# New instruction orders in attention, local attention and scan, with the last two states of each half summed by TensorE one by one

## The chip, the cores and the metric

The kernel runs on one core of a Trainium2 chip, in one launch and in fp32. The metric is the device time in microseconds (us), the median of three runs. The engines are TensorE (PE in the rows, its weight loads PEld), VectorE (DVE), ScalarE (ACT), GpSimd (POOL) and SyncE (SP), which issues the plain DMAs.

## The reference, cut to what matters

Eight sequences of 1024 tokens of width 128 go through four blocks; each adds its result to its input and normalises.

```
x = ln(x + linear_attention(x))          # relu features with decay, 16 heads of 8
x = ln(x + ffn0(x))                      # attention over 8 positions, then top-2 of 16 experts with a capacity
x = ln(x + mamba(x))                     # conv, silu, softplus(delta), selective scan over 16 states, gate
x = ln(x + ternary_ffn(x))               # silu(w1 x) * (w2 x), gelu(h1 .), gelu(h2 .), w3

def step(h, inp):                        # the scan, for each of 256 channels and 16 states
    dA, dBx, Ct = inp
    h = dA * h + dBx
    y = jnp.einsum('bn,bdn->bd', Ct, h)
    return (h, y)
```

## The kernel before

Five stages follow each other, each a block with a barrier at its end.

**Stage A, attention.** One group is one sequence, eight tiles of 128 tokens. A loop takes two groups at a time and each of its steps does both: TensorE turns x (line 258), projects keys and values (263, 267), then queries (273), sums keys by values (277), makes numerators and denominators (284, 286), turns the quotient (292) and projects it (297). VectorE adds biases, divides (228 to 234), adds the residual (242) and normalises (100 to 110), with the root on GpSimd. The four PSUM regions A and B of the two groups are free again only when the sum of line 242 is done (`s_psfree`).

**Stage B, local attention and router.** An order written out by hand for each engine (`TENSOR_B`, `SCALAR_B`, `VECTOR_B`, `GPSIMD_B`): a name with a number, as `AT.4`, is that step for the item as many turns back. GpSimd multiplies queries by keys (385) and weights by values (394), takes the roots (366), and adds H to X (`XA`, 402). VectorE sums the scores, does both softmaxes (495, 497, 501), divides the attention sums (508), adds the residual (518). TensorE sums over keys through the identity, projects and transposes. The scores lie in SBUF; four PSUM pairs go round.

**Routing, scatter and experts** follow (lines 600 to 850). Experts keep TensorE dense.

**Last stage, scan and second FFN.** Eight bodies, one a sequence. A body scans 32 units (two halves of 128 channels, 16 states each) of 1024 steps. For unit u SyncE loads the rows B and C, spread over all partitions, into three buffers each; ScalarE makes dA by exp (1081); VectorE makes the product with B (1203) and the scan (1215) into one of four h buffers; GpSimd multiplies h by C (1408) and, after an odd unit, adds the unit before to it (1414); TensorE adds such a pair to the sum `acc` through the identity (`add_pair`, 1457). GpSimd frees C, and after the add the even h; TensorE frees the odd h. When a half is summed, VectorE gates it (1229). SyncE's queue is in order:

```
for u in range(UNITS):
    if u < UNITS - 2:
        load_b(b, u + 2)
        load_c(b, u + 2)
    elif prep:
        load_b(b + 1, u + 2 - UNITS)
        load_c(b + 1, u + 2 - UNITS)
```

Around the scan a body does the next sequence's preparation and the previous one's FFN, in pieces placed by the lists `TENSOR`, `SCALAR`, `VECTOR`, `GPSIMD` and `SYNC`. In `TENSOR` and `SCALAR` the order is the list itself (`+13` is `add_pair(13)`, `A13` the exp of unit 13, a minus means the body before); the other three say ahead of which unit (`GPSIMD`) or after which (`VECTOR`, `SYNC`) a piece comes. Pieces are: `turn`, `u`, `z`, `bc`, `dt` (projections and convolution), `exp`, `ln`, `one`, `soft` (softplus, its adds on GpSimd), `g0` to `g7` and `mix` (gather and weighted sum of the experts' rows, 1258), `xroot` and `xnorm`, `out`, `T`, `w1`, `w2`, `h1`, `h2`, `w3` (FFN, in two halves a and b of 512 tokens). Two PSUM banks alternate for all of these (`BANK_OF`). Before body 0 the prologue does all of this for sequence 0 and the mix for sequence 1; after body 7 the tail does what is left of the last FFN, half a, then half b.

## Time and profile before

| | us |
|---|---|
| three runs: median (lowest to highest) | 2558.87 (2556.88 to 2560.79) |
| the profiled execution: time | 2553.99 |
| its span | 2552.2 |
| TensorE, VectorE busy | 1758.9, 1466.9 |
| ScalarE, GpSimd busy | 1258.1, 1594.4 |
| granted TensorE clock, mean (share of 2.4 GHz) | 0.852 |

Times in the rows are microseconds from the span's start, ns where marked. Idle time stands in square brackets or behind the second bar, with what ended it: "POOLq L1351" is a wait of GpSimd's own queue at line 1351. A clock of 1.00 is 2.4 GHz, 0.50 is 1.2 GHz; between them lie means over a stretch. Matmuls of fp32 count twice in the rows.

### The profile page before, as it was taken

What the parts mean: (1) busy time and instruction counts of PE and PEld (TensorE: products, weight loads), DVE (VectorE), ACT (ScalarE), POOL (GpSimd) and SP (SyncE); (2) the same over time, 40 slices, a digit from 0 to 9 for tenths busy, and PEclk for the clock granted to TensorE, in tenths of its full rate; (3) what the DMA queues carried; (4) which work ended last, traced back from release to release, by engine and by line L of the source; (5) the groups of instructions that cost most, each with busy time, mean ns of one, the idle gap of its engine ahead of it and who ended that gap; (6) DMA issues with size and microseconds to landing.
All of it is one profiled execution on the core that took longest, in us unless ns stands there. A gap on an engine that the chain in (4) does not pass through costs nothing. (4 is left out here: it accounts for less than half of the span.)

```text
span 2552.2 us, 26661 instructions
## 1 busy us (share of the span) xinstructions
PE 1758.9 (69%) x6288; PEld 977.1 (38%) x6288; DVE 1466.9 (57%) x1915; ACT 1258.1 (49%) x1492; POOL 1594.4 (62%) x1046
## 2 busy tenths in 40 slices
PE   6773777400079833637888888878878888867977
PEld 6663565300068611213333334334333333333433
DVE  4554666430011114778788687687787787787711
ACT  1112443200034315625867867867767868755522
...
GB/s 48 103 164 1 1 1 1 0 93 51 39 139 155 105 50 133 197 194 217 197 182 227 197 181 224 204 172 225 214 185 208 215 197 191 185 229 212 180 13 9
DMA packets 119081, 353.32 MB, mean 138 GB/s; under 512 B 17057, under 2 KB 33881, under 8 KB 118688
## 3 DMA queue, kind: packets, MB, share of 16 engines
...
q14 instruction: 102, 0.84, 0.1%
...
HBM read 309.63 MB, written 43.12 MB: 138 GB/s over the span
## 5 line engine op out<-in xcount | busy, mean ns | idle before, releaser
L1408 POOL TENSOR_TENSOR m_h<-m_h,m_Cs 128x1024 f32<-128x1024 f32 x256 | 607.1, 2378 | 190.5 <-POOLq L1407 131.8
L1215 DVE TENSOR_TENSOR_SCAN m_h<-m_dA,ps 128x1024 f32<-128x1024 f32 x256 | 585.3, 2286 | 121.2 <-DVEq L1212 93.3
L1457 PE MATMUL ps<-m_h,const 128*128 128x512 f32 x512 | 279.3, 673 | 135.8 <-PEq L1455 135.8
L1203 DVE TENSOR_TENSOR ps<-m_Bs,ps 128x1024 f32<-128x1024 f32 x256 | 313.5, 1225 | 37.4 <-DVEq L1199 29.8
L1081 ACT ACTIVATE m_dA<-m_delta,m_rate 128x1024 f32<-128x1024 f32 x256 | 286.8, 1144 | 47.6 <-ACTq L1078 41.0
L1414 POOL TENSOR_TENSOR m_h<-m_h 128x1024 f32<-128x1024 f32 x128 | 301.9, 2359 | 10.0
L1364 POOL DMA_INDIRECT m_got<-slot_outs,m_slots x128 | 129.4, 1011 | 225.9 <-POOLq L1362 189.6
L1537 PE MATMUL ps<-m_hb,wf 128*128 128x512 f32 x512 | 243.7, 632 | 35.8 <-PEq L1437 26.4
L1086 ACT ACT_TABLE_LOAD x143 | 183.5, 1283 | 165.0 <-ACTq L1085 163.5
L1537 PE MATMUL ps<-m_ha,wf 128*128 128x512 f32 x512 | 230.8, 601 | 13.9 <-PEq L1444 9.8
L1457 PEld LDWEIGHTS ps<-m_h,const 128*128 128x128 f32 x512 | 103.4, 211 | 280.5 <-issue 280.5
L777 DVE COPY e_ye<-ps 128x640 f32<-128x640 f32 x32 | 26.4, 825 | 312.5 <-DVEq L776 312.5
L680 POOL DMA_INDIRECT slot_rows<-Z,to_row x128 | 124.7, 974 | 93.2 <-PEq L663 54.6
L1528 PE MATMUL ps<-m_fT,wf 128*128 128x512 f32 x256 | 135.5, 636 | 57.4 <-PEq L1437 36.9
L1081 ACT ACT_TABLE_LOAD x133 | 170.6, 1283 | 8.4 <-ACTq L1080 3.3
L1537 PEld LDWEIGHTS ps<-m_hb,wf 128*128 128x128 f32 x512 | 102.6, 203 | 170.6 <-issue 170.6
L755 ACT ACTIVATE e_xeT<-ps,wa 128x640 f32<-128x640 f32 x32 | 28.3, 885 | 280.3 <-ACTq L754 280.3
L1537 PEld LDWEIGHTS ps<-m_ha,wf 128*128 128x128 f32 x512 | 97.6, 194 | 148.8 <-issue 148.6
L798 PE MATMUL ps<-const,e_xe 128*128 128x128 f32 x160 | 23.9, 282 | 189.1 <-PEq L833 187.9
L1482 PE MATMUL ps<-m_xT,wm 128*128 128x512 f32 x256 | 119.2, 620 | 9.7 <-PEq L1444 9.7
L1258 DVE SCALAR_TENSOR_TENSOR m_x_st<-m_got,wm,m_x_st 128x128 f32<-128x128 f32 x128 | 68.2, 604 | 96.5 <-DVEq L1255 95.3
L1086 ACT ACTIVATE m_ha<-ps,wf 128x512 f32<-128x512 f32 x128 | 85.9, 687 | 50.3 <-ACTq L1085 49.4
...
## 6 DMA issues: line engine op xcount, KB each, us to landing
m_Bs<-bc_rows SPq DMA_DIRECT2D x256, 512.0 KB, 4.8
m_Cs<-bc_rows SPq DMA_DIRECT2D x256, 512.0 KB, 4.0
slot_rows<-zeros SPq DMA_DIRECT2D x20, 512.0 KB, 15.7
...
a_x<-x_dram SPq DMA_DIRECT2D x8, 512.0 KB, 3.8
x_res<-X SPq DMA_DIRECT2D x8, 512.0 KB, 5.6
...
```

The costliest lines, as they stand in the source:

```text
L680: nc.gpsimd.indirect_dma_start(slot_rows, bass.IndirectOffsetOnAxis(ap=to_row[:, t, k:k + 1], axis=0), Z2[:, t, :], None, bounds_check=SLO ...
L1081: nc.scalar.activation(dA[u % RA][:], delta[p][:, u // NS, :], ACT.Exp, scale=rate[:, u:u + 1]).then_inc(s_dA, 1)
L1086: nc.scalar.activation(dst, bank[c], func, **kw).then_inc(j_free[c], 1)
L1203: product = nc.vector.tensor_tensor(dBx, Bs[u % RB][:], dxp, ALU.mult)
L1215: nc.vector.tensor_tensor_scan(h[u % 4][:], dA[u % RA][:], dBx, 0.0, ALU.mult, ALU.add)._wait_ge(v_product, 1).then_inc(v_scan, 1)
L1364: nc.gpsimd.indirect_dma_start(got[:, t, k, :], None, slot_outs, bass.IndirectOffsetOnAxis(ap=slots[:, t, k:k + 1], axis=0)).then_inc(q_go ...
L1408: product = nc.gpsimd.tensor_tensor(h[u % 4][:], h[u % 4][:], Cs[u % RB][:], ALU.mult)
L1414: nc.gpsimd.tensor_tensor(h[u % 4][:], h[u % 4][:], h[u % 4 - 1][:], ALU.add)._wait_ge(g_product, 1).then_inc(g_sum, 1)
L1457: mm = nc.tensor.matmul(acc[:, col[c]], ident, h[u % 4][:, col[c]], start=False, stop=n == NS - 1)
L1482: mm = nc.tensor.matmul(to, w_conv[:, j, o * P:(o + 1) * P], xT[:, j + c * BANK:j + (c + 1) * BANK], start=j == 0, stop=j == TAPS - 1)
L1528: nc.tensor.matmul(take(job), f[piece[0:2]][:, k * P:(k + 1) * P], fT[:], start=True, stop=True).then_inc(j_act if piece[1] == "1" else j_ ...
L1537: mm = nc.tensor.matmul(to, f[layer][:, k * HID + o * P:k * HID + (o + 1) * P], src[:, k, :], start=k == 0, stop=k == MB - 1)
```

## The change

Stage A is written as stage B was: four lists of steps with lags, three PSUM pairs that go round for seven uses a group, separate banks for the key-value sums and the denominators, x in three buffers, and the normalising by ScalarE (`NO`). In stage B the lists are new; VectorE writes 2X plus the projection into X itself, so `XA` on GpSimd goes; the scores lie in PSUM and three pairs are left. In the last stage the lists are new, with lists of its own for body 0 (`TENSOR_0` and so on). Units 14 and 15 of each half (`DIRECT`) go to `acc` without an add on GpSimd, each through the identity, and TensorE frees their C buffers and each h buffer has its own semaphore. The prologue uses all eight PSUM banks, does the second half's softplus after the first decays, the first half's adds on VectorE (`soften_first`), and leaves the mix of sequence 1 to body 0. The tail interleaves both halves of the last FFN over eight banks (`LAST`), with separate statistics for each half. The diff, cut:

```
+            TENSOR_A = ("PQ.3 KV.3 PO.5 TX.2 TA.4 PK.2 PV.2 NM.3").split()
+            SCALAR_A = ("TE.10 QF.8 NO.11 XT.7").split()
+            VECTOR_A = ("Y.6 KF.3 VV.3 AT.4 KM.3").split()
+            GPSIMD_A = ("RT.3 XB.0").split()
...
+            PAIR_OF = {(x, g): n % 3 for n, (x, g) in enumerate((x, g) for x, g in turns(TENSOR_A) if x != "KV")}
+            pair = [PS[c // 2][:, (c % 2) * GN:(c % 2 + 1) * GN] for c in range(3)]
+            kv_sum = [PS[1][:, 2 * BANK + u * (BANK // 2):][:, 0:D + 1] for u in range(2)]
+            den_sum = [PS[1][:, 3 * BANK + u * (BANK // 2):][:, 0:GT * HEADS] for u in range(2)]
...
+                        elif what == "NO":
+                            s.wait_ge(a_norm, 1).then_inc(a_norm, -1)
+                            for t in range(GT):
+                                last = nc.scalar.activation(X[:, at * GT + t, :], y[u][:, t, :], ACT.Identity, bias=nm[u][:, t:t + 1],
+                                                            scale=rs[u][:, t:t + 1])
+                            last.then_inc(a_yfree, 1)
...
-            TENSOR_B = ("T1.0 RT.4 PJ.3 PQ.0 AV0.2 AV1.2 AV2.2 AV3.2 PK.0 AV4.2 AV5.2 PV.0 AV6.2 AV7.2 T2.3 TA.2").split()
-            SCALAR_B = ("EX.3 N1.1 ZT2.5 ZTa.4 LE.5 ZT1.1 QE.1 KE.1 N2.4 VE.1").split()
-            VECTOR_B = ("SM.3 SB.3 X.0 AT.4 S0.2 S1.2 SS.3 S2.2 LM.5 HA.4 S3.2 S4.2 S5.2 S6.2 LS.5 S7.2").split()
-            GPSIMD_B = ("R2.4 R1.0 V6.3 Q0.1 Q1.1 V7.3 XA.4 Q2.1 Q3.1 Q4.1 V0.2 V1.2 V2.2 V3.2 Q5.1 V4.2 Q6.1 V5.2 Q7.1").split()
+            over_keys = lambda t: t.rearrange("p k q h -> p (q h) k")
+
+
+
+            TENSOR_B = ("AV3.3 AV4.3 AV5.3 AV6.3 AV7.3 T2.4 TA.3 RT.4 PJ.3 T1.0 PQ.0 PK.0 AV0.2 PV.0 AV1.2 AV2.2").split()
+            SCALAR_B = ("QE.2 KE.2 LE.6 VE.2 EX.3 N2.5 ZT2.5 N1.1 ZTa.4 ZT1.1").split()
+            VECTOR_B = ("X.0 AT.4 S1.2 S2.2 S3.2 LM.5 HA.4 S4.2 S5.2 S6.2 S7.2 SM.2 SB.2 LS.5 SS.3 S0.1").split()
+            GPSIMD_B = ("Q1.2 Q2.2 Q3.2 Q4.2 V0.3 Q5.2 Q6.2 V1.3 Q7.2 V2.3 V3.3 V4.3 R1.0 V5.3 R2.4 V6.3 V7.3 Q0.1").split()
...
+            PAIR_OF = {(x[0:2] if x == "AV0" else x, g): n % 3 for n, (x, g) in enumerate(MATMULS)}
+            pair = [PS[c // 2][:, (c % 2) * GN:(c % 2 + 1) * GN] for c in range(3)]
+            score = PS[1][:, GN:2 * GN].rearrange("p (k q h) -> p k q h", k=GT, q=GT)
...
-                        elif what == "XA":
-                            g.wait_ge(b_h, 1).then_inc(b_h, -1)
-                            x = Xg[:, :, at, :]
-                            nc.gpsimd.tensor_tensor(x, x, H[:], ALU.add).then_inc(b_hfree, 1)
...
-                            v.wait_ge(b_hfree, 2).then_inc(b_hfree, -2)
-                            own(nc.vector.tensor_tensor(H[:], tiles_of(pair[c]), Xg[:, :, at, :], ALU.add))
+                            v.wait_ge(b_hfree, 1).then_inc(b_hfree, -1)
+                            x = Xg[:, :, at, :]
+                            own(nc.vector.tensor_tensor(H[:], tiles_of(pair[c]), x, ALU.add))
+
+                            own(nc.vector.scalar_tensor_tensor(out=x, in0=x, scalar=2.0, in1=tiles_of(pair[c]), op0=ALU.mult, op1=ALU.add))
...
+            DIRECT = frozenset([14, 15])
...
-            TENSOR = ("w3.1 +29- turn0 +31- turn1 u00 u01 u10 out0 +1 out1 z00 z01 z10 u11 +3 z11 bc0 bc1 +5 T0 w1.0a dt00 "
-                      "dt01 w1.1a w1.2a +7 w2.0a w1.3a w2.1a w2.2a +9 w2.3a dt10 dt11 +11 h1.0a h1.1a T1 h1.2a h1.3a +13 "
-                      "h2.0a h2.1a +15 h2.2a h2.3a +17 w3.0 w1.0b w1.1b w1.2b w2.0b +19 w2.1b +21 w1.3b w2.2b w2.3b h1.0b "
-                      "h1.1b h1.2b +23 h1.3b h2.0b +25 h2.1b +27 h2.2b h2.3b").split()
-            SCALAR = ("A4 A5 A6 turn0 turn1 u00 A7 u01 ynorm1 A8 u10 A9 z00 z01 z10 A10 A11 u11 z11 norm0 A12 bc0 bc1 A13 "
-                      "T0 w1.0a A14 dt00 dt01 A15 w1.1a w1.2a w1.3a exp0 norm1 dt10 A16 dt11 exp1 A17 ln0 ln1 h1.0a A18 "
-                      "h1.1a A19 T1 one0 A20 h1.2a h1.3a one1 A21 h2.0a A22 A23 h2.1a A24 h2.2a h2.3a A25 w1.0b w1.1b w1.2b "
-                      "A26 A27 A28 w1.3b A29 h1.0b A30 h1.1b A31 h1.2b h1.3b A32 xnorm A33 ynorm0 h2.0b A34 h2.1b h2.2b "
+            TENSOR_0 = ("+1 turn0 turn1 u00 u01 +3 u10 z00 z01 z10 z11 +5 u11 bc0 +7 dt00 dt01 bc1 dt10 dt11 +9 +11 +13 +14 "
+                        "+15 +17 +19 +21 +23 +25 +27").split()
+            SCALAR_0 = ("A4 A5 A6 A7 A8 xnorm turn0 turn1 u00 A9 u01 A10 u10 z00 z01 z10 z11 A11 u11 A12 bc0 A13 dt00 dt01 "
+                        "exp0 bc1 A14 A15 ln0 dt10 dt11 A16 A17 A18 A19 A20 exp1 A21 ln1 A22 A23 one0 A24 A25 one1 A26 A27 "
+                        "A28 A29 A30 A31 A32 xnorm A33 A34 A35").split()
+            VECTOR_0 = {1: ["mix1"], 18: ["G0"], 21: ["mix"]}
+            GPSIMD_0 = {1: ["soft10-"], 2: ["xroot", "soft11-"], 3: ["g0"], 4: ["g1", "g2"], 5: ["g3"], 6: ["soft12-"],
+                      7: ["g4"], 9: ["g5"], 10: ["g6"], 12: ["soft00"], 13: ["g7"], 15: ["soft10"], 19: ["soft01"],
+                      21: ["soft11", "soft02"], 22: ["xroot"], 26: ["soft12"]}
+            TENSOR = ("w3.1 +29- +30- +31- turn0 turn1 u00 u01 out0 out1 u10 z00 +1 z01 z10 z11 +3 u11 bc0 T0 dt00 w1.0a +5 "
+                      "+7 w1.1a w1.2a w2.0a dt01 bc1 w2.1a w1.3a w2.2a w2.3a dt10 +9 dt11 h1.0a h1.1a +11 T1 h1.2a h1.3a "
+                      "+13 h2.0a +14 +15 h2.1a h2.2a +17 h2.3a w3.0 w1.0b w1.1b +19 w1.2b w2.0b w1.3b w2.1b w2.2b +21 w2.3b "
+                      "h1.0b +23 h1.1b h1.2b +25 h1.3b h2.0b h2.1b +27 h2.2b h2.3b").split()
+            SCALAR = ("turn0 A4 turn1 A5 A6 u00 A7 A8 u01 ynorm1 u10 A9 A10 A11 z00 z01 z10 A12 z11 u11 norm0 bc0 T0 dt00 "
+                      "A13 w1.0a w1.1a w1.2a norm1 dt01 bc1 w1.3a exp0 A14 dt10 A15 A16 dt11 exp1 A17 ln0 h1.0a h1.1a ln1 "
+                      "A18 T1 A19 A20 A21 h1.2a h1.3a A22 one0 A23 h2.0a one1 A24 A25 A26 h2.1a h2.2a h2.3a w1.0b w1.1b "
+                      "w1.2b w1.3b A27 A28 A29 A30 A31 ynorm0 h1.0b A32 h1.1b h1.2b h1.3b h2.0b A33 h2.1b A34 h2.2b xnorm "
                       "h2.3b A35").split()
-            VECTOR = {0: ["w3.1", "ystats1"], 2: ["G1"], 4: ["out0", "out1", "stats"], 10: ["w2.0a"],
-                      11: ["w2.1a", "w2.2a", "w2.3a"], 19: ["G0"], 21: ["w3.0", "ystats0"], 22: ["w2.0b"],
-                      23: ["w2.1b", "w2.2b", "w2.3b"], 25: ["mix"]}
-            GPSIMD = {1: ["yroot1"], 2: ["g0"], 4: ["g1"], 5: ["root"], 6: ["g2"], 8: ["g3"], 10: ["g4"], 12: ["g5"],
-                      13: ["g6"], 14: ["g7"], 15: ["soft00", "soft10"], 17: ["soft01"], 19: ["soft02"], 22: ["soft11"],
-                      23: ["soft12"], 25: ["yroot0"], 27: ["xroot"]}
-            SYNC = {0: ["route"], 1: ["keep", "residual"], 9: ["rows"], 13: ["store1-"], 22: ["x"], 31: ["store0"]}
+            VECTOR = {0: ["w3.1"], 1: ["ystats1", "G1"], 3: ["out0"], 4: ["out1", "stats"], 9: ["w2.0a"],
+                      10: ["w2.1a", "w2.2a", "w2.3a"], 17: ["G0"], 21: ["w3.0", "ystats0"], 22: ["w2.0b"], 23: ["w2.1b"],
+                      24: ["w2.2b", "w2.3b"], 25: ["mix"]}
+            GPSIMD = {2: ["yroot1"], 3: ["g0"], 4: ["g1", "g2"], 5: ["g3", "root"], 9: ["g4"], 10: ["g5", "g6", "g7"],
+                      15: ["soft00", "soft10"], 17: ["soft01"], 20: ["soft02"], 21: ["soft11"], 23: ["yroot0"],
+                      26: ["soft12", "xroot"]}
+            SYNC = {0: ["route"], 1: ["residual"], 3: ["keep"], 10: ["rows"], 14: ["store1-"], 19: ["x"], 29: ["store0"]}
...
+            FIRST = "turn0 turn1 u00 u10 u01 u11 dt00 dt01 z00 z01 z10 z11 bc0 bc1 dt10 dt11".split()
+            FIRST_BANK = dict(zip(FIRST, (0, 1, 2, 3, 6, 7, 4, 5, 0, 1, 6, 7, 4, 5, 6, 7)))
...
+            LAST = ("out0 out1 T0 w1.0a w2.0a w1.1a w2.1a w1.2a w2.2a w1.3a w2.3a T1 w1.0b w2.0b w1.1b w2.1b w1.2b w2.2b w1.3b w2.3b "
+                    "h1.0a h1.1a h1.2a h1.3a h1.0b h1.1b h1.2b h1.3b h2.0a h2.1a h2.2a h2.3a h2.0b h2.1b h2.2b h2.3b w3.0 w3.1").split()
+            LAST_BANK = {x: (0, 1, 2, 3, 6, 7, 4, 5)[n % 8] for n, x in enumerate(LAST)}
...
-                        sp.wait_ge(q_routefree, 1).then_inc(q_routefree, -1)
+                        if not (isinstance(b, int) and b == 0):
+                            sp.wait_ge(q_routefree, 1).then_inc(q_routefree, -1)
                         sp.dma_start(slots[:], slot_of[:, group(b), :]).then_inc(q_slots, 16)
+                        if isinstance(b, int) and b == 0:
+                            sp.wait_ge(q_routefree, 1).then_inc(q_routefree, -1)
                         sp.dma_start(shares, gate_of[:, group(b), :]).then_inc(q_shares, 16)
...
+                        pieces_of(0, 0, "turn0 turn1 u00 u10 u01 u11 dt00 dt01 z00 z01 z10 z11 bc0 bc1 exp0 ln0 one0".split())
                         for n in range(4):
                             decays(n, 0)
-                        pieces_of(0, 0, ("xnorm",))
+                        pieces_of(0, 0, "dt10 dt11 exp1 ln1 one1".split())
...
-                        if u % 2 == 0:
-                            v.wait_ge(s_evenfree, 1).then_inc(s_evenfree, -1)
-                        elif u % NS != 3:
-                            v.wait_ge(s_oddfree, 1).then_inc(s_oddfree, -1)
+                        if u % NS != 3:
+                            v.wait_ge(s_hfree[u % 4], 1).then_inc(s_hfree[u % 4], -1)
                         elif u // NS or mlp:
                             summed_up(1 - u // NS)
...
+                    def soften_first():
+
+                        d, lo = delta[0][:, 0, :], low[:, 0, :]
+                        v.wait_ge(p_ln, 1).then_inc(p_ln, -1)
+                        own(nc.vector.tensor_tensor(d, d, spare[0], ALU.add))
+                        v.sem_inc(p_one, 1)
+                        v.wait_ge(p_rest, 1).then_inc(p_rest, -1)
+                        own(nc.vector.tensor_tensor(lo, lo, spare[0], ALU.subtract))
+                        v.sem_inc(p_xfree, 1)
+                        own(nc.vector.tensor_tensor(d, d, lo, ALU.add))
+                        v.sem_inc(p_delta, 1)
+                        v.sem_inc(a_delta, 1)
...
                             product = nc.gpsimd.tensor_tensor(h[u % 4][:], h[u % 4][:], Cs[u % RB][:], ALU.mult)
                             summed()
-                            if u % 2 == 0:
+                            if u % NS in DIRECT:
+                                product.then_inc(s_cd, 1)
...
-                        if n == 1:
+                        if n < 2:
                             if k or not gated:
                                 pe.wait_ge(s_accfree, 1).then_inc(s_accfree, -1)
                             gated.clear()
                             for c in range(2):
                                 nc.tensor.matmul(acc[:, col[c]], diag[:, k, :], uu[q][:, k, col[c]], start=True, stop=False)
-                        pe.wait_ge(s_ch, 1).then_inc(s_ch, -1)
+                        if n in DIRECT:
+                            pe.wait_ge(s_cd, 1).then_inc(s_cd, -1)
+                            pe.sem_inc(s_Cfree[u % RB], 1)
+                        else:
+                            pe.wait_ge(s_ch, 1).then_inc(s_ch, -1)
                         for c in range(2):
                             mm = nc.tensor.matmul(acc[:, col[c]], ident, h[u % 4][:, col[c]], start=False, stop=n == NS - 1)
-                        mm.then_inc(s_acc if n == NS - 1 else s_oddfree, 1)
+                        mm.then_inc(s_acc if n == NS - 1 else s_hfree[u % 4], 1)
```

## Rows read from the trace of the kernel before

**Rows 1.** Busy time by stretch: length, engines (instructions), TensorE's clock, DMA share, GB/s.

```profile
0.00:210.00 210.00, 136.29 (x928) 122.94 (x928) 112.23 (x281) 30.15 (x28) 32.36 (x30) 0.86 0.26 96
210.00:500.00 290.00, 197.87 (x1024) 157.45 (x1024) 160.70 (x412) 113.16 (x192) 222.01 (x200) 0.79 0.00 1
...
710.00:882.00 172.00, 161.35 (x1056) 129.11 (x1056) 26.40 (x32) 74.39 (x97) 0.00 (x0) 0.97 0.42 147
882.00:996.84 114.84, 37.19 (x80) 16.10 (x80) 19.04 (x71) 36.17 (x48) 47.11 (x42) 0.67 0.20 62
996.84:1168.96 172.12, 81.69 (x137) 31.32 (x138) 132.83 (x102) 80.91 (x91) 142.18 (x76) 0.69 0.58 193
...
1719.83:1900.26 180.43, 149.46 (x404) 66.92 (x403) 142.02 (x145) 135.24 (x151) 150.01 (x86) 0.96 0.62 205
...
2429.23:2552.20 122.97, 90.37 (x295) 44.97 (x293) 16.73 (x54) 30.50 (x50) 7.50 (x16) 0.92 0.04 11
```

**Rows 2.** Timeline of stage A: start, us, engine, line, operation, count, idle before.

```profile
2.02 112.14 SPq L158 DMA_DIRECT2D a_x<-x_dram  x8
...
8.20 3.65 PE L258 MATMUL ps<-const,a_x 128*128 128x128 f32 x16 [8.20 <-PEq L256]
...
46.38 1.06 PE L258 MATMUL ps<-const,a_x 128*128 128x128 f32 x8
...
55.43 1.94 PE L258 MATMUL ps<-const,a_x 128*128 128x128 f32 x8 [7.99 <-PEq L256]
...
182.39 0.29 DVE L228 TENSOR_TENSOR a_den<-ps,const 128x128 f32<-128x128 f32 x1 [3.04 <-DVEq L227]
...
192.80 1.23 DVE L242 TENSOR_TENSOR a_y<-ps,a_xb 128x1024 f32<-128x1024 f32 x1 [3.26 <-DVEq L241]
...
199.33 2.14 DVE L110 TENSOR_SCALAR X<-a_y,a_mv,a_rs 128x128 f32 x8 [2.54 <-DVEq L108]
```

**Rows 3.** Timeline of one body (from 1719.83), GpSimd, TensorE and VectorE.

```profile
1716.46 4.65 POOL L1408 TENSOR_TENSOR m_h<-m_h,m_Cs 128x1024 f32<-128x1024 f32 x2
...
1725.77 1.88 PE L1457 MATMUL ps<-m_h,const 128*128 128x512 f32 x4
...
1727.80 2.36 POOL L1408 TENSOR_TENSOR m_h<-m_h,m_Cs 128x1024 f32<-128x1024 f32 x1 [3.37 <-POOLq L1407]
...
1802.47 2.35 POOL L1414 TENSOR_TENSOR m_h<-m_h 128x1024 f32<-128x1024 f32 x1
...
1816.86 1.88 PE L1457 MATMUL ps<-m_h,const 128*128 128x512 f32 x4
...
1865.86 8.78 DVE L1258 SCALAR_TENSOR_TENSOR m_x_st<-m_got,wm,m_x_st 128x128 f32<-128x128 f32 x16 [0.60 <-DVEq L1255]
...
1881.72 2.34 POOL L1408 TENSOR_TENSOR m_h<-m_h,m_Cs 128x1024 f32<-128x1024 f32 x1 [9.56 <-POOLq L1351]
...
1887.47 2.35 POOL L1408 TENSOR_TENSOR m_h<-m_h,m_Cs 128x1024 f32<-128x1024 f32 x1 [0.53 <-POOLq L1407]
```

**Rows 4.** Groups by line, stage B (210 to 500): count | busy, mean ns | idle before.

```profile
L402 POOL TENSOR_TENSOR X<-X,b_H 128x1024 f32<-128x1024 f32 x8 | 18.9, 2358 | 0.4 <-POOLq L400 0.4
...
L508 DVE TENSOR_TENSOR b_att<-ps,b_ssum 128x1024 f32<-128x1024 f32 x8 | 9.8, 1225 | 43.8 <-DVEq L505 43.8
```

**Rows 5.** Timeline of the last stage's start.

```profile
890.74 0.59 ACT L1165 COPY wm<-ps 128x512 f32<-128x512 f32 x1 [5.15 <-ACTq L1164]
...
915.91 4.53 DVE L1258 SCALAR_TENSOR_TENSOR m_x_st<-m_got,wm,m_x_st 128x128 f32<-128x128 f32 x16 [29.34 <-DVEq L1255]
...
986.40 7.76 DVE L1258 SCALAR_TENSOR_TENSOR m_x_st<-m_got,wm,m_x_st 128x128 f32<-128x128 f32 x16 [62.63 <-DVEq L1255]
```

**Rows 6.** Groups by line, 1720 to 1900: table loads of ScalarE's evictions.

```profile
L1086 ACT ACT_TABLE_LOAD x20 | 25.7, 1283 | 16.8 <-ACTq L1085 16.5
```

**Rows 7.** DMA issues of the page: count, KB each, us to landing.

```profile
m_Cs<-bc_rows SPq DMA_DIRECT2D x256, 512.0 KB, 4.0
```

**Rows 8.** Timeline of the tail, TensorE.

```profile
2449.67 3.75 PE L1528 MATMUL ps<-m_fT,wf 128*128 128x512 f32 x4 [0.87 <-PEq L1444]
```

550 lines of the change are left out of this document (332 added, 218 removed).

## The prediction

> **What bounds the kernel now.** I read the stretches by stage first [rows 1]: how long each stage takes and how busy each engine is in it. Attention takes 210 us with TensorE busy for 136 and VectorE for 112, so nothing there is full. The second stage takes 290 us with GpSimd busy for 222. Routing, scatter and experts (500 to 882 us) are not touched by the change; of them only the experts' row stands here, because it shows TensorE when it is dense: 161 of 172 us busy, granted clock 0.97. Then come a start of 115 us, eight bodies of the scan (172 us for the first, (2429.23 - 1168.96) / 7 = 180.0 us for the others) and a last stretch of 123 us in which only TensorE works much (90 us).
>
> Next I read the timeline of each stage for who waits. In attention two groups run in lockstep: the reader is to see TensorE idle for 7.99 us before it turns the next pair's x, because the pair before has still to be normalised [rows 2]. In a body GpSimd is busy 150 of 180 us [rows 1], and of the rest 9.56 us is one wait, at the units around the mix on VectorE [rows 3]; so GpSimd sets the pace of a body nearly everywhere but there.
>
> **Stage A (attention).** The pair loop goes; TensorE takes one group's step after the other's, with three PSUM pairs in turn, x three buffers deep, and the normalising moves to ScalarE. Nothing is added to TensorE: its 136.3 us for eight groups are 17.0 us a group at a clock of 0.86. If it is dense, the nearest row is the experts' with 0.97: 136.3 x 0.86 / 0.97 = 121 us (bounds: 117 at full clock, 136 at the clock of now). VectorE has 112.2 / 8 = 14.0 us a group, less 2.14 for the normalising that leaves it: 11.9, under TensorE's 15. ScalarE gets eight small activations a group for that and had 30 us in 210. So TensorE sets the stage. Ahead of it lies the start, 8.2 us to its first transpose, which runs at the lower clock (3.65 us for 16 transposes against 1.06 for eight later) [rows 2]: I add 7 us for that and 6 for the waits of the first turns and of each turn's one transposed x, whose copy TensorE needs at once. After the last group's numerators there is a drain that TensorE doesn't fill: from the division to the sum y 192.80 - 182.39 = 10.4 us with two groups in it, by estimate 8 with one, and from y to its normalised end 199.33 + 2.14 - 192.80 = 8.7 [rows 2]; about 14 without the 3 us that TensorE works in it. 121 + 8 + 13 + 14 = 156 us, where now the stage ends at 210.5: **-54** (-40 if the clock stays, -62 if the first turns wait for nothing). The weights and the zero rows are loaded by SyncE after the last x; its eighth x needs the sum of group 2, which falls in the seventh of eleven turns, so by estimate it leaves well before the 114 us (2.02 + 112.14) of now [rows 2], and what is behind it stays hidden.
>
> A rule of the Trainium skill speaks against the higher clock. The trace first: in a body TensorE has 149 of 180 us and many short waits for a bank, and is granted 0.96 [rows 1]. "TensorE: Matmul & The Clock Gate", section "A second HAM failure mode: psum-queue depth-cycling", says that a TensorE that cycles through PSUM buffers and idles a little between groups of matmuls can be put back to the low clock again and again. By that the stage would keep its 136 us and save 39 instead of 54; the body's row does not show it.
>
> **Stage B.** The add of X on GpSimd goes: eight of 2.36 us, 18.9 us [rows 4]. VectorE gets eight operations of the same shape instead; its nearest row has 1.225 us, so 9.8 us, beside a stage in which it waits 43.8 us in all at the one place where it takes the attention sums [rows 4]: hidden. Scores move to PSUM, so three pairs are left instead of four. GpSimd works 222 of 290 us, and some 30 of the rest are the filling and the draining, which keep their chain. So GpSimd's 18.9 come off, less what VectorE, now at (161 + 10) / 290, holds up once it is nearly level: **-16** (bounds 0 and -22).
>
> **Start of the last stage, and body 0.** Now the slots are loaded only after the folding of the weights (ends 891.3) [rows 5]; then -5 at most. The second group's mix (986.40 to 996.84, 10.4 us [rows 5]) leaves the path for body 0: -10. The softplus of the first half runs alone, and on VectorE: the second half's steps of ScalarE and GpSimd fall out, about three 2.35-us GpSimd operations in all and three more taken at 1.2: -9 by estimate. With eight banks TensorE doesn't wait for evictions and takes dt ahead of z and bc: -4. Sum -28. Body 0 gets the mix (10.4) and three GpSimd operations (7.1) back, into 39 idle us of VectorE and 30 of GpSimd [rows 1]: between 0 and +17.5. Much of that idle time lies at such single waits, so I take +4: **-24** (-10 to -32).
>
> **Bodies 1 to 7.** Units 14 and 15 of each half no longer meet on GpSimd: one add of 2.35 us [rows 3] fewer a half. The one in mid-body is on GpSimd's path: -2.4. The one at the end is not: after its two products (to 1721.1) and the add, GpSimd waits 3.37 us for the next body's first scan anyway [rows 3]. TensorE gets 2 more passes a body, each 1.88 us [rows 3]: 3.8 us, beside 31 idle us in the body's row. Two steps move into GpSimd's 9.56-us wait: the last softplus add (2.35) and the root of x (1887.47 less the 1884.06 at which the product ended, 3.4 less a usual gap: 2.9): -5.3. The price: VectorE's mix slows while GpSimd works, 4.53 us alone [rows 5] against 8.78 [rows 3]; I put +1.6 for the 2.35 us more of company. Sum -6.1. ScalarE's order changes kinds of function 29 times a body instead of 41 (counted in the two lists; a table load is 1.283 us [rows 6]): 15.4 us of ScalarE, which had 135 of 180; that shortens TensorE's waits, not GpSimd's.
>
> The change also adds a wait. The C buffer of a unit that goes alone is given free by TensorE, in TensorE's order, not by GpSimd. Behind it in SyncE's queue stand that C load, then the next B load; VectorE's product waits for B, GpSimd's for C. At the body's end the release now comes behind the last w3 and unit 29: as the trace stands TensorE ends unit 29 at 1725.77 + 1.88 = 1727.6 and GpSimd's first product starts at 1727.80 [rows 3]; with 4.0 us for a C load to land [rows 7] and its issue it would start some 4 later. In mid-body TensorE comes to unit 13 at 1816.86, 12 us after GpSimd had it summed at 1804.8 [rows 3]; with a 3.6-us layer behind it the release of 14 would cost about 3.5. So 0 (TensorE comes earlier, as ScalarE's fewer loads let it) to +8 a body. I let this cancel against the other waits that those loads spare: **-6** for the five bodies with a mix, -2.4 for the two without: -30 - 5 = **-35** (bounds -85 and +25).
>
> **Tail.** TensorE's chain runs half by half; now both halves' layers are interleaved over eight banks. Its busy 90 us at 0.92 [rows 1] are 83 at full clock, of which some 77 by estimate are layers that can follow each other without a wait. Before them the way from the last gate to the first layer is 2449.67 - 2429.23 = 20.4 us [rows 8]; with statistics of half a group I estimate 11. After them stay the sum, the statistics, the root, the normalising and the store, about 10. 11 + 77 + 10 + 3 of waits = 101 against 123: **-22** (-15 to -27).
>
> **Sum.** -54 - 16 - 24 - 35 - 22 = -151. The profiled execution took 2553.99 us (span 2552.2), so 2403; the median of the runs shown is 2558.87, 4.9 above it, so **2408 us**.
>
> **Rivals.** (1) The release through TensorE is late as the rows have it: 7 ends of bodies x 4.2 and 8 middles x 3.5 = 57 more, 2465. For it: TensorE's lateness now; against: its lighter ScalarE. 0.12. (2) Stage A keeps its clock: +15, 2423. 0.10; the Trainium skill's rule above gives this. (3) With ScalarE's loads gone all waits of GpSimd but the mix's shrink: a body falls to GpSimd's own 150 - 4.8, its small gaps (some 10) and what is left of the mix's wait, about 165 to 168: 7 us more in each of seven bodies, 2359. 0.15. (4) The change doesn't do what it says: three PSUM pairs make the new orders wait for evictions as the lockstep did, A saves 10 and B nothing: +60, 2468. 0.08. (5) Slower than before: if TensorE gets to every release as late as to unit 13 (12 us), and the 4-us landing comes on top and two products (4.7) off, each of 15 releases stops GpSimd and VectorE for some 11 us, with a layer of 3.6 us ahead of it for 15: 2408 + 15 x 13 = 2603. It decides from 10 us each. The places are there, but so late a TensorE is seen at one place in a body only: 0.03. The forecast, 2385 to 2435, keeps 0.52.
>
> The range 2350 to 2465 holds the forecast, (2), most of (3) and parts of (1) and (4). About 0.2% (5 us) is what a measurement tells here from no change: faster 0.96, within 0.01, slower 0.03.
>
> **What would show it.** Right: the second stage's first operation at about 156 us, TensorE's clock there near 0.95; no GpSimd add of X in B, and turns of 27 us; the first scan some 86 us after the experts; bodies of 174 us with the mix's wait on GpSimd under 5; the tail near 101. Wrong: long waits of GpSimd for C and of VectorE for B right after units 14, 15, 30 and 31; VectorE full in B; the second mix as a hole in body 0. What would make the prediction wrong most is the bodies: 1 us in each is 7, and their orders I could only weigh by which engine sets the pace.

## The result, and the profile after

| | before | after |
|---|---|---|
| median of 4 runs each, us (lowest to highest) | 2557.88 (2554.37 to 2560.79) | 2483.64 (2479.74 to 2489.52) |
| ratio, 95% interval | | 0.9712 (0.9688 to 0.9737) |
| profiled execution: span | 2552.2 | 2479.7 |

The change is faster by 74 us; 151 were forecast, and 2483.64 lies above the range of 2350 to 2465. First the stretches of the kernel after, as in [rows 1]: attention, second stage, start, body 0, one steady body, and the tail from the last gate.

```profile
0.00:154.60 154.60, 121.67 (x928) 111.06 (x928) 86.92 (x218) 51.20 (x89) 36.12 (x46) 0.95 0.36 131
154.60:448.50 293.90, 197.09 (x1024) 160.61 (x1024) 167.95 (x417) 113.61 (x192) 199.54 (x192) 0.77 0.00 1
831.00:923.74 92.74, 35.65 (x80) 15.95 (x80) 14.24 (x44) 26.12 (x38) 32.86 (x36) 0.70 0.24 73
923.74:1103.94 180.20, 87.63 (x144) 32.21 (x145) 147.40 (x132) 90.24 (x101) 148.97 (x79) 0.69 0.57 188
1653.71:1836.42 182.71, 156.85 (x407) 70.86 (x406) 143.12 (x144) 115.06 (x133) 145.65 (x84) 0.95 0.63 202
2374.41:2479.70 105.29, 84.97 (x264) 43.51 (x264) 14.95 (x45) 28.46 (x48) 6.85 (x17) 0.93 0.03 8
```

The reader is to see three things. TensorE in attention is as dense and as fast as the forecast had it (121.67 us at 0.95). GpSimd in the second stage has lost its work (199.5 instead of 222.0 us), and the stage has not become shorter. In a body GpSimd has lost some 4 us and ScalarE 20, TensorE has gained some 7, and the body has not become shorter either. Cut at the same instructions in both traces (second stage: VectorE's first operation to the end of its last; start: last expert matmul to the first product with B; bodies: product to product, the last one to its gate), the account is:

| part | forecast | before, us | after, us | measured |
|---|---|---|---|---|
| attention | -54 | 211.3 | 154.9 | -56.5 |
| second stage | -16 | 288.0 | 293.5 | +5.6 |
| routing to experts | 0 | 379.8 | 381.5 | +1.6 |
| start | -28 | 119.1 | 93.9 | -25.2 |
| body 0 | +4 | 173.3 | 180.2 | +6.9 |
| bodies 1 to 7, to the last gate | -35 | 1257.7 | 1270.5 | +12.8 |
| tail from the gate | -22 | 123.0 | 105.3 | -17.7 |
| sum | -151 | 2552.2 | 2479.7 | -72.5 |

Two parts hold nearly all of the miss: the bodies (47.8 us) and the second stage (21.6 us).

**The second stage.** GpSimd's groups in it: count | busy, mean ns | idle before.

```profile
L419 POOL TENSOR_TENSOR b_qk<-b_Q,b_K 128x1024 f32<-128x1024 f32 (+3 forms) x64 | 88.6, 1413 | 11.6 <-POOLq L418 11.6
L428 POOL TENSOR_TENSOR b_av<-b_attn,b_V 128x1024 f32<-128x1024 f32 (+3 forms) x64 | 74.9, 1190 | 7.2 <-POOLq L427 6.8 <-POOLq L396 0.4
...
L398 POOL TENSOR_SCALAR b_nm<-b_mv 128x8 f32<-128x8 f32 x16 | 3.9, 245 | 58.3 <-POOLq L397 57.7
```

The last of these groups in the kernel before:

```profile
L364 POOL TENSOR_SCALAR b_nm<-b_mv 128x8 f32<-128x8 f32 x16 | 4.1, 254 | 30.4 <-POOLq L363 29.8
```

The add of X [rows 4] is gone, and the wait for the moments ahead of a root (L398) has grown from 30.4 to 58.3 us. Half of the growth lies at the last two roots, where the stage drains (29.2 us against 15.7); 15 us lie at four roots in mid-stage, where no root waited more than 0.5 us before. One turn shows what stands behind the wait in mid-stage:

```profile
272.18 1.00 POOL L428 TENSOR_TENSOR b_av<-b_attn,b_V 128x256 f32<-128x256 f32 x2 [0.43 <-POOLq L427]
...
273.00 6.20 PE L617 MATMUL ps<-b_av,const 128*128 128x384 f32 x20
...
280.36 1.64 DVE L493 BATCH_NORM_STATS2 b_st<-X 128x6 f32<-128x128 f32 x8
...
283.43 1.23 DVE L539 TENSOR_TENSOR b_att<-ps,b_ssum 128x1024 f32<-128x1024 f32 x1 [0.54 <-DVEq L536]
...
285.20 1.94 PE L578 MATMUL ps<-const,b_att 128*128 128x128 f32 x8 [4.31 <-PEq L573]
...
287.26 1.01 ACT L467 COPY b_zTa<-ps 128x1024 f32<-128x1024 f32 x1 [1.50 <-ACTq L456]
...
290.20 3.76 PE L583 MATMUL ps<-wa,b_zTa 128*128 128x128 f32 x16
...
294.23 1.22 DVE L550 TENSOR_TENSOR b_H<-ps,X 128x1024 f32<-128x1024 f32 x1 [2.98 <-DVEq L548]
...
300.04 0.24 POOL L398 TENSOR_SCALAR b_nm<-b_mv 128x8 f32<-128x8 f32 x1 [4.33 <-POOLq L397]
...
303.25 1.00 POOL L428 TENSOR_TENSOR b_av<-b_attn,b_V 128x256 f32<-128x256 f32 x2 [0.43 <-POOLq L427]
```

This is a ring: an item's last two products on GpSimd (272.18), their sums on TensorE, the division on VectorE (283.43, behind the statistics of another item), turn, copy, projection, H, moments, GpSimd's root (300.04, after a wait of 4.33), and behind that root in GpSimd's queue the next item's last two products (303.25). It takes 303.25 - 272.18 = 31.07 us. Between the last products of the eight items lie 26.8, 28.4, 31.1, 31.0, 28.2, 24.2 and 24.3 us, 193.9 in all; before the change they were 27.6, 30.0, 29.1, 30.0, 29.6, 21.4 and 19.1, 186.7 in all. So the ring makes two full turns of 31 us, and the last two turns, in which the stage empties, have grown as well.

**The seam of two bodies**, here at 1653.71, GpSimd, TensorE, SyncE and VectorE:

```profile
1646.95 4.75 POOL L1533 TENSOR_TENSOR m_h<-m_h,m_Cs 128x1024 f32<-128x1024 f32 x2
...
1651.92 5.44 PE L1687 MATMUL ps<-wf,m_hb 128*128 128x128 f32 x32 [2.92 <-PEq L1582]
...
1655.76 0.33 SPq L1085 DMA_DIRECT2D m_Cs<-bc_rows  x1
...
1657.19 5.32 PE L1599 MATMUL ps<-m_h,const 128*128 128x512 f32 x12
...
1660.00 2.35 POOL L1533 TENSOR_TENSOR m_h<-m_h,m_Cs 128x1024 f32<-128x1024 f32 x1 [8.30 <-POOLq L1532]
1661.26 1.23 DVE L1298 TENSOR_TENSOR ps<-m_Bs,ps 128x1024 f32<-128x1024 f32 x1 [2.84 <-DVEq L1294]
1662.34 1.04 PE L1616 MATMUL ps<-const,m_x_st 128*128 128x128 f32 x8
...
1688.14 1.88 PE L1599 MATMUL ps<-m_h,const 128*128 128x512 f32 x4
...
1690.17 2.29 DVE L1308 TENSOR_TENSOR_SCAN m_h<-m_dA,ps 128x1024 f32<-128x1024 f32 x1 [4.33 <-DVEq L1305]
```

GpSimd ends unit 31 at 1651.70. TensorE waits 2.92 us for the input of w3, does w3, then three passes (units 29, 30, 31), and only then turns the next x. The load of C for unit 0 leaves at 1655.76, and GpSimd, which waited 3.37 us at this place before [rows 3], waits 8.30. Two readings offer themselves: the release of C comes late (rival 1), or TensorE itself comes late for all that follows.

The last two rows show where TensorE holds VectorE. TensorE adds unit 1 (1688.14), which frees the h buffer of unit 1, and VectorE, after a wait of 4.33 us for that buffer, scans unit 5 into it 2.03 us later. The distance is 2.03 us in each of bodies 2 to 5 of this run and of every run below that keeps the new lists; in the kernel before it is 9.4 to 9.5, so there the add of unit 1 was not what the scan waited for. In the kernel before, w3 also stood behind a shorter wait:

```profile
1722.12 3.81 PE L1545 MATMUL ps<-wf,m_hb 128*128 128x128 f32 x32 [0.96 <-PEq L1444]
```

**The mix**, in the body that ends at this seam: VectorE's weighted sum, then GpSimd's wait for it.

```profile
1613.81 10.92 DVE L1351 SCALAR_TENSOR_TENSOR m_x_st<-m_got,wm,m_x_st 128x128 f32<-128x128 f32 x16 [0.59 <-DVEq L1348]
...
1627.69 0.25 POOL L1494 TENSOR_SCALAR wm<-wm 128x8 f32<-128x8 f32 x1 [6.50 <-POOLq L1493]
```

### The profile page after: what moved, and what is told of

Read it like the earlier page. It is cut to its first block and busy times, and to the rows that moved or that the text cites. A ratio compares the mean times of both kernels' runs of the same rounds, so it can differ in the third digit from the quotient of the medians.

```text
span 2479.7 us, 26760 instructions
## 1 busy us (share of the span) xinstructions
PE 1766.9 (71%) x6352; PEld 987.7 (40%) x6352; DVE 1467.9 (59%) x1862; ACT 1164.8 (47%) x1468; POOL 1529.3 (62%) x1039
## 5 line engine op out<-in xcount | busy, mean ns | idle before, releaser
L1599 PE MATMUL ps<-m_h,const 128*128 128x512 f32 x576 | 290.3, 637 | 91.7 <-PEq L1597 88.9
L1541 POOL TENSOR_TENSOR m_h<-m_h 128x1024 f32<-128x1024 f32 x112 | 263.4, 2352 | 8.8
L1679 PE MATMUL ps<-m_hb,wf 128*128 128x512 f32 x448 | 217.1, 636 | 44.7 <-PEq L1582 40.5
L1599 PEld LDWEIGHTS ps<-m_h,const 128*128 128x128 f32 x576 | 114.8, 204 | 250.3 <-issue 250.3
L1679 PE MATMUL ps<-m_ha,wf 128*128 128x512 f32 x448 | 199.6, 596 | 9.5 <-PEq L1582 9.5
L831 PE MATMUL ps<-const,e_xe 128*128 128x128 f32 x160 | 24.2, 285 | 189.8 <-PEq L866 188.6
L1679 PEld LDWEIGHTS ps<-m_hb,wf 128*128 128x128 f32 x448 | 89.3, 204 | 165.1 <-issue 165.1
L1624 PE MATMUL ps<-m_xT,wm 128*128 128x512 f32 x256 | 130.9, 666 | 14.4 <-PEq L1582 13.7
L1670 PE MATMUL ps<-m_fT,wf 128*128 128x512 f32 x224 | 115.1, 624 | 30.2 <-PEq L1582 19.7
L1679 PEld LDWEIGHTS ps<-m_ha,wf 128*128 128x128 f32 x448 | 84.5, 191 | 121.7 <-issue 121.7
L1351 DVE SCALAR_TENSOR_TENSOR m_x_st<-m_got,wm,m_x_st 128x128 f32<-128x128 f32 x128 | 83.8, 725 | 32.5 <-DVEq L1348 31.3
```

Of the source, the lines that this page charges most:

```text
L1541: nc.gpsimd.tensor_tensor(h[u % 4][:], h[u % 4][:], h[u % 4 - 1][:], ALU.add)._wait_ge(g_product, 1).then_inc(g_sum, 1)
L1599: mm = nc.tensor.matmul(acc[:, col[c]], ident, h[u % 4][:, col[c]], start=False, stop=n == NS - 1)
L1624: mm = nc.tensor.matmul(to, w_conv[:, j, o * P:(o + 1) * P], xT[:, j + c * BANK:j + (c + 1) * BANK], start=j == 0, stop=j == TAPS - 1)
L1670: nc.tensor.matmul(take(job), f[piece[0:2]][:, k * P:(k + 1) * P], fT[:], start=True, stop=True).then_inc(j_act if piece[1] == "1" else j_ ...
L1679: mm = nc.tensor.matmul(to, f[layer][:, k * HID + o * P:k * HID + (o + 1) * P], src[:, k, :], start=k == 0, stop=k == MB - 1)
```

## Experiments

Each run has its own measurements of the kernel before on the same chip, so kernels are compared by their ratio to it. Each is an edit of the changed kernel or, where said, of the run pairs_again; times of stages and bodies are those of each run's one profiled execution. R is the late release of C, T and L that TensorE sets the pace, G that GpSimd does, H the hand-over, S that TensorE sets it at a body's start alone, C and K the ring and its rival in the second stage.

**1. c_by_gpsimd**

```
-                                product.then_inc(s_cd, 1)
+                                product.then_inc(g_product, 1)
+                                g.wait_ge(g_product, 1).then_inc(g_product, -1)
+                                g.sem_inc(s_Cfree[u % RB], 1)
+                                g.sem_inc(s_cd, 1)
...
-                            pe.sem_inc(s_Cfree[u % RB], 1)
```

> The changed kernel, but GpSimd itself frees the C buffer of units 14, 15, 30 and 31 when its product is done; TensorE still adds these units one by one. Theory R (the release through TensorE is late, rival 1): GpSimd's wait for C at the first unit of a body falls from 7.6 to 8.5 us to under 5, VectorE's wait of about 3 us for B at the second unit goes, and bodies 1 to 7 lose some 4 us each: about 2456 us. Theory T (TensorE's new order is late for everything, the h buffers above all): bodies change by less than 1 us: 2478 to 2486.

2474.77 us, ratio 0.9682 (0.9654 to 0.9710), not clear of the change's own 0.9712. The same product of unit 0:

```profile
1652.07 2.35 POOL L1533 TENSOR_TENSOR m_h<-m_h,m_Cs 128x1024 f32<-128x1024 f32 x1 [5.67 <-POOLq L1532]
```

The wait falls from 8.30 to 5.67, and what is left of it lasts to the end of the scan of unit 0 (1651.56), so C no longer sets it; VectorE's wait for B at the second unit falls from 2.84 to 0.83. Bodies 1 to 7 take 1269.6 us against 1270.5. The release was late, as rival 1 has it, and cost next to nothing: R falls.

**2. pairs_again** empties `DIRECT` and takes `+14` and `+30-` out of TensorE's lists.

> The changed kernel with its new lists, but units 14 and 15 are added on GpSimd in pairs as before, and TensorE has two passes a body fewer. Theory R: 4 us a body back for the release, 2.4 lost for the add in mid-body on GpSimd: about 2472. Theory T: TensorE is 3.8 us lighter, and a body falls by about that: 2457. Theory G (GpSimd sets the pace of a body, as the prediction had it): 2.4 to 4.7 us a body more, 2500 to 2517.

2467.79 us, ratio 0.9654 (0.9626 to 0.9682); bodies 1 to 7 take 1255.4 us, 15.1 fewer. The single adds are a loss of 15 us, and a body with two more adds on GpSimd is not longer: G falls for this place. The same steps of a body as above, from w3 to the scan of unit 5 (body start 1647.72):

```profile
1644.26 5.44 PE L1687 MATMUL ps<-wf,m_hb 128*128 128x128 f32 x32 [2.92 <-PEq L1582]
...
1652.97 1.04 PE L1616 MATMUL ps<-const,m_x_st 128*128 128x128 f32 x8
...
1677.06 1.88 PE L1599 MATMUL ps<-m_h,const 128*128 128x512 f32 x4
...
1679.09 2.29 DVE L1308 TENSOR_TENSOR_SCAN m_h<-m_dA,ps 128x1024 f32<-128x1024 f32 x1 [2.62 <-DVEq L1305]
```

**3. old_lists_direct** puts the five steady lists of before back, with `+30-` behind `+29-` and `+14` ahead of `+15`.

> The changed kernel with the steady lists of the kernel before (bodies 1 to 7), into which only the two single adds are put; the start, body 0 and the tail stay changed. If the new lists are what made the bodies longer: bodies fall to some 2 us under those of before, in all about 2456. If the single adds are what did it: bodies stay at 183 to 186 us, about 2484 or more.

2500.6 us, ratio 0.9792 (0.9767 to 0.9817); bodies 1 to 7 take 1280.1 us. The new lists are not what made the bodies longer.

**4. old_lists_pairs** undoes both.

> The changed kernel with the steady lists of the kernel before and the pairs on GpSimd as before: both parts of the bodies' change undone. Both theories: bodies 1 to 7 take what they took before, 12.8 us less in all than in the changed kernel: about 2471. If it is not so, the stages around them (start, body 0, tail) set the difference, and not the bodies' own change.

2479.47 us, ratio 0.9701 (0.9677 to 0.9725). Bodies 1 to 7 take 1256.4 us (before 1257.7), as expected; the total doesn't come down to 2471, since body 0, whose lists now hand over to others, takes 194.7 us instead of 180.2. So single adds cost 23.7 us with the old lists and 15.1 with the new, and the new lists by themselves gain 1 us in all seven bodies.

**5. pairs_pe_more**, on pairs_again:

```
+                            if n == NS - 1:
+                                nc.tensor.matmul(acc[:, col[c]], ident, h[u % 4][:, col[c]], start=False, stop=False)
```

> The kernel of the run pairs_again, with the pair of units 14 and 15 of each half put through TensorE twice (its sum counts that pair double): the two passes of 1.88 us a body that the single adds cost, without their buffers, waits and releases. Theory L (TensorE's load sets the pace of a body): bodies 1 to 7 lose most of what undoing the single adds gave, 10 to 26 us of time more: 2478 to 2494. Theory H (the hand-over of the h and C buffers through TensorE is what costs, not its load): 2466 to 2472.

2493.16 us, ratio 0.9759 (0.9738 to 0.9780); bodies 1 to 7 take 1281.4 us, 26.0 more than in pairs_again. The load alone costs all that the single adds cost, and more. L holds, H falls.

**6. pairs_gp_less**, on pairs_again: `some = slice(0, 8 if u in (5, 11, 21, 27) else GN)` in GpSimd's add.

> The kernel of the run pairs_again, with four of GpSimd's 16 adds a body cut to 8 columns (most of units 4, 10, 20 and 26 is left out of the sum): 4 x 2.35 = 9.4 us of GpSimd a body fewer. Theory G (GpSimd sets the pace, as the prediction had it): bodies 6 to 9 us shorter, about 2410. Theory L (TensorE does): under 1.5 us a body, 2458 or more.

2450.75 us, ratio 0.9592 (0.9565 to 0.9619): between the two. 9.4 us of GpSimd are worth 2.7 us of a steady body, and 1.8 of these are there at the scan of unit 5, ahead of the first of the body's four shortened adds.

**7. pairs_pe_less**, on pairs_again: `depth = MB if layer == "h1" else 2` in TensorE's hidden layers.

> The kernel of the run pairs_again, with TensorE summing two of the four parts of the last FFN's second hidden layer in the bodies (half of that layer is left out): eight matmul pairs of 0.44 us x 2 a half, some 7 us of TensorE a body fewer. Theory L: bodies 4 to 7 us shorter, 2418 to 2440. Theory G: under 1.5 us a body, 2458 or more.

2452.19 us, ratio 0.9602 (0.9578 to 0.9626). The steady bodies don't move (182.3 against 182.0); the gain lies in the last two, 165.3 and 162.5 us against 174.4 and 171.2. In the middle of a steady body TensorE's work is hidden. So neither engine sets the pace of a whole body.

**Where in a body?** The start of a unit's scan after that of unit 0, us, mean of bodies 2 to 5 of each trace:

| kernel | unit 5 | unit 10 | unit 25 | unit 26 | next body |
|---|---|---|---|---|---|
| before | 33 | 53 | 142 | 158 | 183.6 |
| after | 37 | 67 | 144 | 162 | 186.6 |
| c_by_gpsimd | 38 | 67 | 144 | 162 | 185.6 |
| pairs_again | 33 | 63 | 139 | 157 | 182.0 |
| pairs_pe_more | 37 | 66 | 144 | 161 | 186.4 |
| old_lists_direct | 35 | 55 | 145 | 161 | 186.9 |
| old_lists_pairs | 33 | 54 | 142 | 157 | 183.2 |
| pairs_gp_less | 31 | 60 | 137 | 154 | 179.3 |
| pairs_pe_less | 34 | 63 | 138 | 157 | 182.3 |
| direct_mid (9) | 33 | 63 | 140 | 157 | 182.5 |
| adds_first (10) | 30 | 61 | 138 | 156 | 180.6 |
| start_pe_less (14) | 34 | 65 | 143 | 160 | 184.9 |

With the new lists, what the extra passes cost is there at unit 5 and doesn't grow much later. From it theory S. (With the old lists, where the scan of unit 5 doesn't wait for the add of unit 1, half of it, 1.9 of 3.7 us, is there at unit 5; which wait makes the rest is not shown.)

The way to unit 5, from w3 to TensorE's add of unit 1, in the same bodies, means:

| kernel | start of w3 to the turn of x, us | the turn to the add of unit 1, us | granted clock in the latter |
|---|---|---|---|
| after | 10.4 | 25.4 | 0.88 |
| pairs_again | 8.7 | 22.8 | 0.98 |
| pairs_pe_more | 10.4 | 24.9 | 0.90 |
| adds_first (10) | 5.3 | 23.4 | 0.96 |
| start_pe_less (14) | 10.0 | 22.6 | 0.81 |

Of the 4.2 us by which unit 5 comes earlier in pairs_again than in the changed kernel, 1.7 are the pass itself; the other 2.5 lie behind it, in the same steps at a higher granted clock.

**8. b_chain**

```
-            SCALAR_B = ("QE.2 KE.2 LE.6 VE.2 EX.3 N2.5 ZT2.5 N1.1 ZTa.4 ZT1.1").split()
-            VECTOR_B = ("X.0 AT.4 S1.2 S2.2 S3.2 LM.5 HA.4 S4.2 S5.2 S6.2 S7.2 SM.2 SB.2 LS.5 SS.3 S0.1").split()
+            SCALAR_B = ("QE.2 KE.2 LE.6 VE.2 EX.3 N2.5 ZT2.5 ZTa.4 N1.1 ZT1.1").split()
+            VECTOR_B = ("AT.4 X.0 S1.2 S2.2 S3.2 LM.5 HA.4 S4.2 S5.2 S6.2 S7.2 SM.2 SB.2 LS.5 SS.3 S0.1").split()
```

> The changed kernel, with two steps exchanged on two engines in stage B: VectorE divides the attention sums (AT) ahead of the statistics of the next X, and ScalarE copies the turned quotient (ZTa) ahead of the next normalising. Theory C (a closed chain sets a turn: GpSimd's last two products, the sums over keys on TensorE, AT, turn, copy, projection, H, its statistics, GpSimd's root, and again the last two products): the root's inputs come some 4 us earlier, GpSimd's wait for them of 4.3 us a turn goes, a turn falls from 31.1 to about 27 us and the time by 25 to 32 us, to about 2450. Theory K (TensorE's lower clock or VectorE's fill sets the turn): less than 8 us.

2461.45 us, ratio 0.9641 (0.9612 to 0.9670), 18 us less than the change. The turn:

```profile
270.92 1.00 POOL L428 TENSOR_TENSOR b_av<-b_attn,b_V 128x256 f32<-128x256 f32 x2 [0.43 <-POOLq L427]
...
275.50 1.22 DVE L539 TENSOR_TENSOR b_att<-ps,b_ssum 128x1024 f32<-128x1024 f32 x1
...
286.13 1.22 DVE L550 TENSOR_TENSOR b_H<-ps,X 128x1024 f32<-128x1024 f32 x1 [2.88 <-DVEq L548]
...
294.47 0.24 POOL L398 TENSOR_SCALAR b_nm<-b_mv 128x8 f32<-128x8 f32 x1
```

The root of 294.47 has no wait ahead of it, and the products' starts with the next queries lie 271.88 - 244.96 = 26.9 and 298.68 - 271.88 = 26.8 us apart: GpSimd is full. Theory C holds for the mechanism and the turn. The time fell by less than expected: three of the seven turns became 4.2 to 4.8 us shorter, the other four 1.4 at most. How much the exchange gives varies: with the same second stage it ended at 430.5 us here and at 431.3, 435.0, 439.0 and 441.0 in the profiles of the runs best_adds, best_mid, best_adds_c and best_pairs, against 444.6 to 452.5 in all runs without the exchange.

**9. direct_mid**: `u in DIRECT` instead of `u % NS in DIRECT`, without `+30-`.

> The changed kernel, with the single adds kept in the first half (units 14 and 15) and undone at the end of the second (30 and 31, in a pair on GpSimd again). Theory S (TensorE sets the pace in the first ten units of a body, and there alone; the single add that stands at the body's start costs in full): a body as in pairs_again or up to 2.4 us shorter, 180 to 182 us, and 2454 to 2471. Theory H (a single add costs where it stands, by its load or its hand-over): half of the cost stays, bodies of 184 us, 2476 to 2480.

2470.22 us, ratio 0.9673 (0.9656 to 0.9689), not clear of pairs_again's 0.9654, and a body of 182.5 us, as there (182.0). The single add in mid-body costs nothing that these figures show and, against the forecast's -2.4, brings nothing.

**10. adds_first**

```
-            TENSOR = ("w3.1 +29- +30- +31- turn0 turn1 u00 u01 out0 out1 u10 z00 +1 z01 z10 z11 +3 u11 bc0 T0 dt00 w1.0a +5 "
+            TENSOR = ("+29- +30- w3.1 +31- turn0 turn1 u00 u01 out0 out1 u10 z00 +1 z01 z10 z11 +3 u11 bc0 T0 dt00 w1.0a +5 "
```

> The changed kernel, with the adds of units 29 and 30 of the body before put ahead of the last layer w3 of its second half instead of behind it (the tail unchanged). TensorE waits some 2.9 us there for the layer's input. Theory S: the two passes fall into that wait and the body's start is 2 to 3.8 us earlier: 2457 to 2471. Theory R (late release of C): the same two passes come earlier, so unit 30's buffer is free earlier too, and GpSimd's wait for C of about 8 us at the first unit falls to 4 to 6; the time as in theory S or up to 10 us less. If TensorE's start is not what sets the body: 2480 or more.

2456.88 us, ratio 0.9616 (0.9600 to 0.9632), 25 us less than the change; its interval touches that of pairs_again (0.9626 to 0.9682). A body is 6.0 us shorter than in the changed kernel. Its seam:

```profile
1638.59 3.60 PE L1599 MATMUL ps<-m_h,const 128*128 128x512 f32 x8
1642.02 3.73 PE L1687 MATMUL ps<-wf,m_hb 128*128 128x128 f32 x32
1645.59 1.88 PE L1599 MATMUL ps<-m_h,const 128*128 128x512 f32 x4
1647.31 1.04 PE L1616 MATMUL ps<-const,m_x_st 128*128 128x128 f32 x8
1650.45 7.11 PE L1624 MATMUL ps<-m_xT,wm 128*128 128x512 f32 x16 [2.11 <-PEq L1582]
```

The two passes (3.60) fill the wait of 2.92, and w3 takes 3.73 instead of 5.44 us, so x is turned 5.3 us after w3's start instead of 10.4. This is the same TensorE work in another order: what counted was its place. A body gains more than the 2 to 3.8 us expected, since the granted clock came with the place: w3 ran at 1.00 instead of 0.69, and the way from the turn to the add of unit 1 at 0.96 instead of 0.88 (table above).

**11. best_pairs and 12. best_mid** put experiments 2 (or 9) and 8 together with `+29-` ahead of w3, and in the tail with the last sum and its gate ahead of w3.

> All that helped, put together: pairs on GpSimd as before, unit 29's pair added ahead of w3, the exchange in stage B, and in the tail the last sum added and gated ahead of w3 of the second half. From pairs_again 2468: stage B 18 us less, the tail 5 to 9 us less, the body's start 0 to 1.9 us each: 2425 to 2447.

> As best_pairs, but with the single adds of units 14 and 15 in the first half. Theory S: as best_pairs or up to 2.4 us a body less: 2410 to 2447. Theory H: 2 us a body more than best_pairs: 2440 to 2460.

2450.64 us (0.9592, 0.9576 to 0.9608) and 2453.35 us (0.9590, 0.9563 to 0.9618): no difference between them, and less gain than expected. The last gate comes 6.0 us earlier after its body's start in best_pairs (167.7 against 173.7), and the tail behind it is 4.5 longer (109.8 against 105.3): w3 only changed sides. And their second stages ended at 441.0 and 435.0 us, 6 and 12 earlier than in pairs_again (447.4), not 18.

**13. best_adds** is 8 and 10 together, on the changed kernel.

> The changed kernel with the adds of units 29 and 30 ahead of w3 and the exchange in stage B, and nothing else: the two single edits that helped most. If they are as independent as their places: 2457 less 18, 2435 to 2445, under every kernel so far. If stage B's gain was that run's own: 2450 or more.

2440.2 us, ratio 0.9560 (0.9538 to 0.9581): 115 us under the kernel before, and some 39 us (0.0152 of the time before) under the change. The two edits add up, as expected.

**14. start_pe_less**: `for j in range(2, TAPS)` in TensorE's convolution, two of the four taps left out, in the prologue too.

> The changed kernel with two of the convolution's four taps left out: each of its four steps is 2.2 us of TensorE shorter, and three of them stand ahead of the first add of the new body (unit 1). Theory S (TensorE sets the pace at the body's start): a body 4 to 6.6 us shorter, 180 to 182.6 instead of 186.6, and some 30 to 50 us in all: 2435 to 2455. The same cut of 7 us in the second half's hidden layers, in the run pairs_pe_less, moved no steady body. If the start's price is the adds' own hand-over and not TensorE's work: under 1 us a body, 2470 or more.

2453.32 us, ratio 0.9600 (0.9583 to 0.9617), but the body is 184.9 us: 1.7 shorter, not 4 to 6.6. Part of the rest is the start (first product at 918.0 instead of 923.7). From the turn to the add of unit 1 it takes 2.8 us less (table above): in the body at 1640.92 TensorE was busy for 16.16 of 21.75 us there, in the changed kernel's at 1653.71 for 21.17 of 25.80, 5.0 us of work less and 1.0 us of waits more, and the mean granted clock there fell from 0.88 to 0.81. So S in its strict form falls: of the work taken out of the chain's middle more than half is given back, while a pass put ahead of the chain costs more than its length.

**15. best_adds_c** is 13 with 1.

> As best_adds, with GpSimd freeing the C buffers of the single units itself. Theory S: 0 to 1 us a body less than best_adds, 0 to 7 us in all. Theory R (the release of C costs apart from the load): 2 to 4 us a body less, 14 to 28 us.

2439.49 us, ratio 0.9555 (0.9529 to 0.9580); bodies 1 to 7 take 1242.4 us against 1242.8. The release of C has no price of its own here either.

## Why the prediction was wrong

**Attention: right**, -56.5 against -54, and for the reason given: no lockstep, TensorE dense, its 136.3 us become 121.67 at a granted clock of 0.95. By the rule of "TensorE: Matmul & The Clock Gate", section "A second HAM failure mode: psum-queue depth-cycling" (the Trainium skill), three pairs in turn could have held the low clock and the 136 us; in this stage the trace does not show it.

**Second stage: wrong, +5.6 against -16, outside the bounds of 0 and -22.** The step that failed is "So GpSimd's 18.9 come off", as time of the stage. The add did come off GpSimd (222.0 to 199.5 us), but the new order closed a ring of which GpSimd is one link: two full turns took 31.1 and 31.0 us, with GpSimd waiting 4.3 in each. I looked for the fullest engine, not for the closed path through the lists; VectorE's wait of 43.8 us for the attention sums was read as room, and the division behind that wait is a link of the ring. Experiment 8 shows it: two exchanged names and the turn is 26.8, the 27 that was forecast. That run keeps the three PSUM pairs, so they are not what held the stage (rival 4). The premise that the filling and the draining "keep their chain" failed too: from the last item's last product to the end of the stage it takes 36.8 us instead of 32.8.

**Start: nearly right**, -25.2 against -28. **Body 0** +6.9 against +4. **Tail** -17.7 against -22. For these three only the sums were measured; no run takes their terms apart.

**Bodies 1 to 7: wrong, +12.8 against -35, inside the bounds.** The step that failed is TensorE's two more passes, "3.8 us, beside 31 idle us in the body's row", costed at nothing. Those idle us lie elsewhere. At the seam TensorE's chain (w3, the last adds, turning and convolving the next x, the add of unit 1) sets when VectorE can scan unit 5, 2.03 us behind that add. A pass put in front of the chain costs more than its 1.88 us: 4.6 us a body (186.6 against 182.0), which direct_mid places in the second half's single add alone; some 1.7 us of it are the pass, some 2.5 the lower granted clock behind it. The premise "GpSimd sets the pace of a body nearly everywhere" failed with it: with two adds a body more on GpSimd bodies 1 to 7 were 15.1 us shorter (experiment 2), and 9.4 us of GpSimd less made it 2.7 shorter (experiment 6). The gain of that edit, -2.4 a body on GpSimd, did not come either (experiment 9). Rival 1 named this place, and its price of 57 us is near the 48 that the bodies missed by, but its mechanism is not it: undoing the release changed 0.9 us in seven bodies.

The moves around the mix were mis-sized too. The wait there fell from 9.56 [rows 3] to 6.50 us, where under 5 was forecast, and the mix rose from 8.78 to 10.92, +2.1 where +1.6 was. With pairs the new lists make a steady body 1.2 us shorter than the old ones (182.0 against 183.2), where -5.3 + 1.6 = -3.7 was forecast: they are some 10 us behind at unit 10 and win them back by unit 25. ScalarE's loads of tables did fall by 15.4 us a body, and no run shows a gain that would be theirs (rival 3).
